# Integer FFN weights turned to f16 by their transfers instead of by ScalarE

**Trace summary.** How to read it: one execution, slowest core, us unless ns; L and a number is a source line. 1 busy time by engine, 2 the same in 40 slices (tenths; PEclk the granted TensorE clock), 3 DMA queues, 4 the chain that set the end, 5 groups by cost and what they waited for, 6 DMA issues and landing times. The chain is left out here.

```text
span 1023.7 us, 26003 instructions
## 1 busy us (share of the span) xinstructions
PE 985.0 (96%) x8192; PEld 822.8 (80%) x8192; DVE 757.3 (74%) x1932; ACT 706.8 (69%) x1609; POOL 760.9 (74%) x1102
## 2 busy tenths in 40 slices
PE   0799999999999999999999999999999999999998
PEld 0568888888888888888888888888888888888887
DVE  5788777777777777777778778778778678778553
ACT  3586776777777776777777776776776676776654
POOL 5678778777777777777777777777777787776554
PEclk9899999999999999999999999999999999999999
DMA  6243444353443443443443343345343343343332
GB/s 197 63 83 73 97 76 89 89 96 77 88 101 72 90 103 73 89 100 75 90 96 82 85 94 88 79 94 88 79 94 89 70 102 87 80 94 73 73 63 63
DMA packets 229031, 89.46 MB, mean 87 GB/s; under 512 B 206112, under 2 KB 224032, under 8 KB 228896
## 3 DMA queue, kind: packets, MB, share of 16 engines
q1 hardware_dynamic: 222752, 71.01, 34.2%
q0 software_dynamic: 6144, 16.79, 5.5%
HBM read 20.65 MB, written 16.78 MB: 37 GB/s over the span
## 5 line engine op out<-in xcount | busy, mean ns | idle before, releaser
L481 POOL TENSOR_TENSOR hid_l<-hid,hid_h 128x512 f16<-128x512 f32 x192 | 222.1, 1158 | 18.0 <-ACT hid_h L830 15.9
L1285 DVE SCALAR_TENSOR_TENSOR hid<-ps_u,sg 128x512 f32<-128x512 f32 x192 | 131.4, 685 | 110.7 <-POOL hid_l L481 84.3
L1711 PE MATMUL ps_g<-y_t,gate_w 128*128 128x256 f16 x1536 | 199.0, 273 | 1.0 <-ACT sg L824 1.0
L1711 PE MATMUL ps_u<-y_t,up_w 128*128 128x256 f16 x1536 | 199.0, 273 | 0.0
L1742 PE MATMUL ps_d<-down_w,hid_h 128*128 128x256 f16 x768 | 177.8, 273 | 1.5 <-POOL hid_l L481 1.5
L1742 PE MATMUL ps_d<-down_w,hid_l 128*128 128x256 f16 x768 | 177.8, 273 | 0.0
L1711 PEld LDWEIGHTS ps_g<-y_t,gate_w 128*128 128x128 f16 x1536 | 150.0, 98 | 29.9 <-issue 1.7
L1711 PEld LDWEIGHTS ps_u<-y_t,up_w 128*128 128x128 f16 x1536 | 150.2, 98 | 17.4
L400 POOL DMA_INDIRECT raw<-table,idx_all x128 | 134.5, 1051 | 31.7 <-issue 16.2
L824 ACT ACTIVATE sg<-ps_g 128x512 f32<-128x512 f32 x192 | 112.6, 587 | 24.5 <-PE ps_g L1711 24.4
L1635 PE MATMUL ps_k<-wqkv_h,x_t 128*128 128x512 f16 x256 | 98.0, 383 | 26.6 <-DVE wqkv_l L1101 25.2
(11 more groups left out here) (95 smaller groups left out, 2268.0 us busy)
## 6 DMA issues: line engine op xcount, KB each, us to landing
out<-result SPq DMA_DIRECT2D x64, 256.0 KB
raw<-table,idx_all POOLq DMA_INDIRECT x128, 3.3
x_t<-x_hl SPq DMA_TRANSPOSE x64
o_t<-o_hl SPq DMA_TRANSPOSE x64, 3.9
y_t<-y_hl SPq DMA_TRANSPOSE x64, 3.1
wqkv_f<-w_qkv SPq DMA_DIRECT2D x1, 768.0 KB, 5.4
gate_i<-w_gate SPq DMA_DIRECT2D x1, 768.0 KB, 9.3
up_i<-w_up SPq DMA_DIRECT2D x1, 768.0 KB, 11.2
```

The source lines that it names most:

```text
L481: pool.tensor_tensor(hid_l[:, 2 * p:2 * p + 2, :], hid[:, p, :, :], hid_h[:, 2 * p:2 * p + 2, :], ALU.subtract).then_inc(hl_done, 1)
L1285: dve.scalar_tensor_tensor(hid[:, p, :, :], ps_u[:, :, :], 0.5 / INT8, sg[:, n % 2, :, :], ALU.mult, ALU.mult).then_inc(hid_done, 1)
L1711: last = pe.matmul(dst[:, j, :], w[:, c, cols], y[:, half, c, :, :].rearrange("p t d -> p (t d)"), start=(half == 0 and j == 0 and c == 0) ...
```

**Starting point.**

- median of 3 runs: 1027.37 us (1024.17 to 1027.92)
- profiled execution, its own time: 1025.45 us
- span of the profile: 1023.7 us
- TensorE busy: 985.0 us, 96% of the span
- VectorE, ScalarE, GpSimd busy: 757.3, 706.8, 760.9 us
- granted TensorE clock, mean: 0.996

**Reference program.**

```python
def layer(x, weight, W_qkv, qn_w, kn_w, W_out, b_out, w_gate, w_up, w_down):
    h = take(fake_quantize_tcfp8(weight, 32), x)              # (128, 128, 256)
    h = h + attention(layernorm(h), W_qkv, qn_w, kn_w, W_out, b_out)
    y = layernorm(h)
    gate = einsum('bsd,hd->bsh', y, w_gate / 127)             # hidden 768
    up   = einsum('bsd,hd->bsh', y, w_up / 127)
    return h + einsum('bsh,dh->bsd', silu(gate) * up, w_down / 127)
```

**Modification.** The three FFN weights are no longer loaded as int32 and copied. Three transfers, issued by GpSimd, read int32 from memory and write f16 into the tiles that TensorE reads. They stand in GpSimd's order behind the gathers of group 1 and ahead of the block scale of group 0. TensorE waits for the transfers instead of for the copies. The three int32 tiles are gone.

```diff
--- before.py
+++ after.py
@@ sync engine @@
             sp.dma_start(wout_f[:, :, :], w_out.rearrange("(c p) n -> p c n", p=P)).then_inc(wout_landed, 16)
-            sp.dma_start(gate_i[:, :, :], w_gate.rearrange("(c p) n -> p c n", p=P)).then_inc(gate_landed, 16)
-            sp.dma_start(up_i[:, :, :], w_up.rearrange("(c p) n -> p c n", p=P)).then_inc(up_landed, 16)
-            sp.dma_start(down_i[:, :, :], w_down.rearrange("(j p) n -> p j n", p=P)).then_inc(down_landed, 16)
@@ GpSimd @@
+            def load_ffn_weights():
+
+                pool.dma_start(gate_w[:, :, :], w_gate.rearrange("(c p) n -> p c n", p=P)).then_inc(gate_landed, 16)
+                pool.dma_start(up_w[:, :, :], w_up.rearrange("(c p) n -> p c n", p=P)).then_inc(up_landed, 16)
+                pool.dma_start(down_w[:, :, :], w_down.rearrange("(j p) n -> p j n", p=P)).then_inc(down_landed, 16)
+
...
                 gather(0, 0)
                 gather(1, 0)
                 gather(1, 1)
+                load_ffn_weights()
                 block_scale(0)
                 gather(2, 0)
                 gather(2, 1)
@@ ScalarE @@
-            def gate_weights():
-                act.wait_ge(gate_landed, 16)
-                act.activation(gate_w[:, :, :], gate_i[:, :, :], ACT.Copy).then_inc(gate_ready, 1)
-
-            def up_weights():
-                act.wait_ge(up_landed, 16)
-                act.activation(up_w[:, :, :], up_i[:, :, :], ACT.Copy).then_inc(up_ready, 1)
-
-            def down_weights():
-                act.wait_ge(down_landed, 16)
-                act.activation(down_w[:, :, :], down_i[:, :, :], ACT.Copy).then_inc(down_ready, 1)
-
...
                 high_weights()
-                up_weights()
                 magic_number(2)
...
                 x_high(3)
-                down_weights()
                 o_high(1)
...
                 key_square(3, 1)
-                gate_weights()
                 key_relu(3, 1)
@@ TensorE, in gate, up and down @@
-                    pe.wait_ge(gate_ready, 1)
+                    pe.wait_ge(gate_landed, 16)
...
-                    pe.wait_ge(up_ready, 1)
+                    pe.wait_ge(up_landed, 16)
...
-                    pe.wait_ge(down_ready, 1)
+                    pe.wait_ge(down_landed, 16)
```

More of the change, by code:

```diff
@@ L70, in lm_tower @@
         wout_l = sb("wout_l", [P, C, D], F16)
-        gate_i = sb("gate_i", [P, C, HID], I32)
-        up_i = sb("up_i", [P, C, HID], I32)
-        down_i = sb("down_i", [P, J, D], I32)
         gate_w = sb("gate_w", [P, C, HID], F16)
@@ L169, in lm_tower @@
         bias_ready = sem("bias_ready")
-        gate_ready = sem("gate_ready")
-        up_ready = sem("up_ready")
-        down_ready = sem("down_ready")
         rows_landed = [sems(f"rows_landed_{t}", 2) for t in range(TILES)]
```

**Forecast.** TensorE was taken to bound the kernel, so only the opening counts: first matmul 4 to 6 us later, less up to 1 us, about +5 us on 1027.4, gives 1032.5 us, range 1027.5 to 1039.

**Outcome.** New time over old: 1.0027, so close to no change.

The changed kernel took 1028.36 us (median of 20 runs, 1025.91 to 1030.81), the kernel before, run beside it, 1025.09 us. The ratio is 1.0027, with a 95% interval from 1.0018 to 1.0035: about 2.8 us slower, clear of noise, and about half of what was forecast.

A forecast was written before the change was run, and what follows sets the result against it.

The forecast's parts named there:

- a fixed TensorE stream: From 120 us on TensorE's work is fixed, busy 379.88 of 380 us to 500 us; only the opening counts.
- The cost of issuing: GpSimd, ahead of group 0's block scale: three transfers at 1 to 2 us each, 3 to 5 us in all.
- the delays overlap: Opening: the delays overlap rather than add up; first matmul 4 to 6 us later.
- The q, k, v weights: Opening: they share the transfer engines with the FFN weights, land later than 12.78 us, and GpSimd waits before signing them.
- The rows behind the weights: Group 2's gathers queue behind the FFN weights in GpSimd's queue; VectorE already waits 2.40 us for them, until 19.04 us.
- The ScalarE copies: Three removed copies of 1.47 us each; only the one at 61.78 us can give time back, at most about 1 us.
- The strongest counter-case: Opening: issues under 1 us each, group 2's rows near 19 us, first matmul under 2 us later, copy's 1 us back: 1028 us.

The follow-up runs named there:

- the first four experiments: GpSimd stand-in work in the kernel before (1.0010); in the changed kernel, transfers behind group 0's x (1.0032), the same plus small early transfers (1.0051), group 2's rows first (1.0010).

**Why the prediction was right in direction and about twice too large.**

**Main cause.** The change moved TensorE's first matmul from 25.24 to 27.75 us, by 2.5 us, and after 90 us TensorE has no gap in which to catch up: the kernel is 1.0027 times as long, about 2.8 us. Some 1.7 us of the 2.5 are the FFN weights ahead of the table rows of group 2 in GpSimd's transfer queue, and some 0.8 us are GpSimd's time for issuing. Two runs show the split. With the rows of group 2 issued ahead of the three transfers, and the signs no earlier than in the changed kernel, the first matmul came at 26.03 us and the kernel took 1.0010 times the time of before. With GpSimd kept busy for as long by two operations on spare tiles, and the weights loaded the old way, the first matmul came at 25.9 us, and the ratio was again 1.0010. Both intervals reach down to 1 and overlap that of the changed kernel, so the split is read from the first matmul more than from the times. The times show apart from each other only this: with the transfers issued only when the transposed x of group 0 had landed, the ratio was 1.0007 (0.9998 to 1.0017), against 1.0027 (1.0018 to 1.0035).

**What bounds the kernel.** The prediction said that a fixed TensorE stream follows the opening, so that only the opening counts. That held: 380.00 of 380 us busy from 120 to 500 us in the changed kernel, 379.88 before, and a span that grew by 2.7 us for a first matmul 2.5 us later. What else moved nearly cancels: TensorE idled 0.8 us less behind its first matmul, and its matmuls took 986.1 us instead of 985.0.

**The cost of issuing was over-sized; this is the term that failed.** The prediction went from a gather's 0.95 us for 128 rows to 1 to 2 us for each of three transfers with 256, 256 and 768 rows, 3 to 5 us in all, and from that to a first matmul 4 to 6 us later. They took 0.81, 0.78 and 0.89 us, 2.4 us from the first start to the last end, and the first matmul came 2.5 us later. The number of rows hardly enters: with 8 columns of each row they took 0.81, 0.78 and 0.88 us. Nor did all of the 2.4 us arrive at the end. GpSimd had waited 0.46 us for the block maximum of group 0 ahead of its block scale, and a further 1.1 us of slack lay behind it: with neither issues nor bytes ahead, the low part of group 0's x started at 19.07 us, against 20.18 us in the kernel before, which stood waiting for the rows of group 2. The prediction did say that the delays overlap, but put their common size even above that of the issuing, and gave the waits that were there before no part in absorbing it.

**The q, k, v weights did not land later.** The prediction expected them to share the transfer engines with the FFN weights, so that GpSimd would stand still ahead of the signs. They landed 4.4 us after issue, against 5.4 us before, and GpSimd went into the signs with no wait at all at 14.30 us. With the FFN weights issued only at 20.17 us they took 4.5 us, so the FFN weights cost them nothing. The two hardly met: in the changed kernel GpSimd's queue moved only 0.13 MB from 8 to 13 us, and it moved as much from 8 to 12 us where it issued these weights only at 12.23 us. So the bulk of the FFN weights moved only after 13 us, although all three had been issued by 10.24 us; why, no run shows, nor why the q, k, v weights took 5.4 us before. The early place didn't even bring the weights in sooner: issued at 7.86 or at 12.23 us, the gate weights landed at 17.0 us. The Trainium skill, "DMA: Bandwidth & Descriptors", section "Queues, rings and completion order", says that each transfer engine takes turns between its queues. The trace agrees where both queues had data to move: from 13 to 15 us GpSimd's queue moved 0.26 MB and SyncE's 0.22 MB.

**The rows behind the weights: right, and the larger part.** VectorE's wait for group 2's rows grew from 2.40 to 3.37 us, although it came to that wait later. The gathers issued from 9 to 22 us landed after 8.2 us (median), and after 3.1 us once they stood ahead of the weights. In the kernel before they shared the engines with the same weights from another queue and landed after 7.7 us: issued 2.0 us later in the changed kernel, they landed 2.5 us later. The later issue alone doesn't set this: with GpSimd kept busy on spare tiles for as long and the weights loaded the old way, the rows, issued 0.4 us later than in the changed kernel, released VectorE 2.0 us earlier. The Trainium skill, "DMA: Bandwidth & Descriptors", section "SWDGE vs HWDGE vs iDMA", says that only one queue is allocated to transfers issued by GpSimd. The traces agree: they show one queue for all of GpSimd's transfers, and the rows landed behind the weights or ahead of them as they were issued.

**The ScalarE copies.** The prediction gave at most 1 us back. TensorE's idle time between its first matmul and 120 us fell from 8.0 us (94.8 less 86.8 busy) to 7.5 us (92.2 less 84.7). Three copies of the same size put back into the changed kernel made it 1.0048 times as long as before instead of 1.0027, with overlapping intervals; 0.6 us of that had begun before the first copy, and the idle time rose by 0.2 to 0.3 us only. The term's value stays open, and with it whether it is under the 1 us that the prediction allowed.

**The number and the chances.** The measured 1028.36 us lies within the stated range, in part because the kernel before, run beside it, took 1025.09 us and not the 1027.4 us that the sum started from; as a difference, 2.8 us were measured and 5 forecast. The outcome, within 0.5%, had been given 0.46, and slower by more than 0.5%, given 0.5, leaned on the over-sized issuing. The strongest counter-case (issues under 1 us each, rows of group 2 still near 19 us, first matmul under 2 us late, 1028 us) had the price of the issues right and the rows wrong: VectorE got them at 21.55 us. That its 1028 us is close to the measured time is luck; as a difference it stands for 0.6 us and was as far off as the forecast.

**What to carry to other kernels.**

A transfer issued by GpSimd costs that engine about 0.8 us here, almost whatever its size, and then stands ahead of every later gather of that engine: price both, and put the gathers that something waits for in front. Issued early is not moved early: 4.4 us of an earlier issue brought the gate weights in no sooner. A bulk load moved to a later time collides with other transfers; look for what is in flight there, above all transpositions. Taking 1.7 us off the first matmul gained nothing here: the next groups' gaps and a lower granted clock took it back.

**What the runs showed of the hardware that was not expected.**

- Casting transfers were counted with half the bytes (384 KB each, not 768 KB) and were hardly faster for it. From 15 to 19 us the counted rate was some 185 to 230 GB/s with int32 to f16, and some 365 to 440 GB/s with plain int32 in the kernel before: per int32 element the pace is nearly the same. The queue changed together with the cast, so which of the two sets this pace isn't shown. The rows are of the transfer view from 9 to 22 us, in 40 equal slices, first the kernel before, then the changed one:

```profile
GB/s 132 369 397 406 388 340 337 259 123 76 57 72 205 309 366 325 359 384 441 432 425 388 413 425 385 400 381 394 366 372 369 353 359 347 366 353 186 73 82 47
```

```profile
GB/s 284 406 416 435 391 388 255 107 60 50 60 88 219 260 257 246 224 232 221 211 213 219 216 203 213 194 199 183 202 199 198 240 322 350 164 41 25 0 214 189
```

- A transposition that takes 3.3 us from issue to the matmul it releases (22.74 to 26.03 us) took 7.5 us (20.30 to 27.8 us) when the casting transfers were issued beside it, and 8.2 us (22.35 to 30.54 us) in another run. Whether plain transfers of that size would do the same wasn't tried.
- A VectorE operation on 128x2 elements took 2.60 us instead of 0.16 us while GpSimd did two subtractions on tiles of 128x512, and ended with them (9.96 against 9.94 us). The Trainium skill, "SBUF — State Buffer", section "SBUF: two separate sides", tells of a pair of ports that GpSimd and a VectorE operation with two inputs lock against each other. The trace agrees in that VectorE's operation ended with the subtractions; but its record starts at 7.36 us, 0.5 us ahead of the first of them (7.90 us), so who took the ports first isn't shown. GpSimd's issues of transfers, in the changed kernel, had no such effect: there the same operation took 0.16 us.
- The granted clock fell to its lower level once in the opening of the kernel before (a mean of 0.51 from 36 to 42 us) and twice in that of the changed kernel (0.50 from 38 to 44 us and from 52 to 54 us). Ahead of it TensorE had been busy 1.05 of 2 us (34 to 36 us) before, and 1.05 of 2 us (36 to 38 us) and 1.12 of 2 us (50 to 52 us) after the change; but 0.85 of 2 us, from 54 to 56 us in the kernel before, was followed by no fall. Executions differ in it: of the 20 runs of the changed kernel the 7 with a mean granted clock of 1.000 took 1026.8 us on average, the other 13 took 1029.1 us. Of 23 runs of the kernel before beside the first four experiments the 7 with 1.000 took 1023.75 us, the other 16 took 1026.5 us. The change costs 3.0 us in the one class and 2.6 us in the other, so the clock is not its cause. (These 23 runs were not taken beside the 20; for those that were, no clock is on record.)
